# Source degrees of the first edge list from a key column of the row sums, in a one-core graph kernel

**Profile.** One profiled execution on the slowest core, in us unless ns is written; L12 is line 12 of the kernel. 1 busy time (PEld: TensorE's weight loads), 2 busy tenths in 40 slices (PEclk: granted clock), 3 DMA queues, 4 the chain that ended last, 5 costly groups with the idle time before them and its releaser, 6 DMA issues. The chain is left out here.

```text
span 7102.0 us, 61605 instructions
## 1 busy us (share of the span) xinstructions
PE 3702.1 (52%) x15984; PEld 2719.3 (38%) x15984; DVE 3381.3 (48%) x6423; ACT 775.8 (11%) x1790; POOL 3452.9 (49%) x3683
## 2 busy tenths in 40 slices
PE   0001111111111649599899856666655555656896
PEld 0000000000000216499878633434344444435785
DVE  9843222222222984688862445555543333346313
ACT  8100000000000042200022300000000000003232
POOL 2767777777676000000601266666666666650353
PEclk9999999999999999799999977777877777676898
DMA  4333333333332000088900233333333333322224
GB/s 110 98 91 96 92 96 92 97 92 96 92 95 84 0 2 1 1 291 279 318 18 1 68 89 89 92 90 90 91 90 89 91 89 89 89 80 77 64 72 153
DMA packets 572489, 662.15 MB, mean 93 GB/s; under 512 B 197300, under 2 KB 430580, under 8 KB 571918
## 3 DMA queue, kind: packets, MB, share of 16 engines
q0 software_dynamic: 140640, 350.92, 16.5%
q1 hardware_dynamic: 294296, 198.59, 9.9%
q10 hardware_dynamic: 137238, 108.92, 5.2%
HBM read 518.48 MB, written 139.66 MB: 93 GB/s over the span
## 5 line engine op out<-in xcount | busy, mean ns | idle before, releaser
L1784 POOL DMA_INDIRECT rows<-projected_rows,pw_in x1564 | 1497.8, 958 | 887.6 <-issue 439.1
L2043 PE MATMUL pg<-rows,hot 128*125 x3328 | 1120.0, 482 | 912.0 <-DVE agg L1796 395.9
L708 POOL DMA_INDIRECT rows_by_src_a<-ring,pos_src x1216 | 1187.7, 977 | 482.4 <-issue 475.5
L1059 PE MATMUL pqkv<-hots 128*126 128x450 bf16 x1042 | 458.6, 595 | 1506.3 <-issue 952.9
L2043 PEld LDWEIGHTS pg<-rows,hot 128*125 128x125 f32 x3328 | 736.7, 236 | 1283.0 <-issue 1172.4
L1796 DVE TENSOR_TENSOR agg<-agg,pg 125x256 f32 x832 | 347.5, 418 | 1190.8 <-remote 752.3
L1059 PEld LDWEIGHTS pqkv<-hots 128*126 128x126 bf16 x1042 | 193.0, 216 | 1772.6 <-issue 1036.2
L734 DVE TENSOR_TENSOR hots<-pctx,src_low 128x1800 bf16<-128x1800 f32 x131 | 264.8, 2022 | 962.2 <-remote 704.3
L1208 POOL DMA_INDIRECT z_rows<-in_L_gnn_z_in,z_idx x50 | 70.1, 1402 | 1100.8 <-ACTq L1168 1065.7
L1870 DVE SCALAR_TENSOR_TENSOR hot<-pw_in,m_block_first,g_numbers 128x250 f32<-128x250 f32 x832 | 393.0, 472 | 119.7 <-issue 75.5
L734 DVE TENSOR_TENSOR hots<-pctx,XT 128x1800 bf16<-128x1800 f32 x131 | 264.0, 2015 | 316.0 <-remote 250.1
(11 more groups left out here) (484 smaller groups left out, 5824.6 us busy)
## 6 DMA issues: line engine op xcount, KB each, us to landing
ring<-in_edge_attr SPq DMA_DIRECT2D x142, 704.0 KB
XT<-rows_by_src_a ACTq DMA_DIRECT2D x252, 387.0 KB, 3.9
win<-rows_by_src_b SPq DMA_DIRECT2D x112, 387.0 KB
rows<-projected_rows,pw_in POOLq DMA_INDIRECT x1564
rows_by_src_a<-ring,pos_src POOLq DMA_INDIRECT x1216
XT<-moe_results SPq DMA_DIRECT2D x25, 448.0 KB
e_w<-in_L_ffn_W SPq DMA_DIRECT2D x16, 512.0 KB
R<-in_x SPq DMA_DIRECT2D x1, 5600.0 KB
```

What stands on the lines that cost most here:

```text
L708: pool.indirect_dma_start(rows_a_d if c < CA else rows_b_d, bass.IndirectOffsetOnAxis(ap=pos_src[:, c:c + 1].bitcast(U32), axis=0), ring4[ ...
L1059: mm = pe.matmul(pqkv[0:ABREAST * HI, which, 0:ABREAST * LOW], hots[:, o + LO + j * HI:o + LO + (j + ABREAST) * HI], hots[:, o + j * LOW:o ...
L1784: pool.indirect_dma_start(rows[:, (2 * (g % RU) + r) * D:(2 * (g % RU) + r + 1) * D], None, proj_d, bass.IndirectOffsetOnAxis(ap=pairs_of( ...
L2043: mm = pe.matmul(pg[0:P, s % 4, 0:D], hot[:, ((s % 4) * 2 + r) * P:((s % 4) * 2 + r + 1) * P], rows[:, bass.ds(place_of(codes[g]) % RU * ( ...
```

**Starting point.**

| what | value |
|---|---|
| timed runs, median | 5616.68 us |
| span of the profiled execution (the only time on record for it) | 7102.0 us |
| busy share of the span: PE, DVE, ACT, POOL | 52%, 48%, 11%, 49% |
| counting steps on DVE: first start, last start (trace) | 582.1, 2534.3 us |
| one counting step after the scatter's end (trace, at 2311.77 and 2314.30 us) | 2.53 us |
| DVE's second comparison of a step (L737) | 0.67 us |
| GpSimd's last scatter; mix; windows of the first list (trace) | about 2305; 2536 to 2960; 2960 to 3327 us |
| windows of the second list and projection | 3327 to 3596 us |
| GpSimd's key copies (L696), 143 of them: busy, idle before | 31.1, 61.2 us |

**Task.**

```python
src, dst = edge_index
in_deg  = minimum(segment_sum(ones, dst, 6250), 511)
out_deg = minimum(segment_sum(ones, src, 6250), 511)
edge_proj = edge_attr @ W_sum + b_sum                 # 128 -> 256
sum3d = segment_sum(edge_proj, src, 6250)
x + z_in[in_deg] + z_out[out_deg] + cent_term + vor_term + sum3d
# then: attention mix, feed-forward on the top half, and a second layer
# (edge gather from src to dst, linear attention mix, mixture of experts)
```

**Change tried.** Sources are stored as keys plus 1, and the tables of the windows' first nodes are raised by 1 with them. The window products change places: the one-hot is the weight and the 129 columns of the window, key included, are the moving data, so `acc` holds a node on a partition and its 129th column the sum of keys. After the first list's windows that column, divided by the node's own key and rounded, is the node's number of edges in the first list. The digits then count only the second list's sources (29 steps instead of 131) and all targets. The z_out index is made after the windows. `acc` is transposed tile by tile before the projection, and b_sum comes in as a product with one row of degrees.

```diff
-                ch.step(dve.tensor_scalar(base[...], ps[...], float(P), None, ALU.mult))
+                ch.step(dve.tensor_scalar(base[...], ps[...], float(P), 1.0, ALU.mult, ALU.add))
...
-    ACC = (NT + 1) * P
-    acc = XT[:, 0:ACC]
+    SUMS = ED + 1
+    ACC = (NT + 1) * SUMS
+    acc = XT[0:P, 0:ACC]
...
-        GROUPS = [(c, min(GROUP, EF + 1 - c)) for c in range(0, EF + 1, GROUP)]
+        GROUPS = [[(c, min(GROUP, -(-(EF + 1 - c) // ABREAST) * ABREAST)) for c in range(first, EF + 1, GROUP)] for first in (CA, 0)]
...
+            pool.iota(node_i[:], pattern=[[P, NT]], base=1, channel_multiplier=1).then_inc(nodes_made, 1)
...
-                pool.tensor_copy(ring4[:, h, 0:count, ED], pair_w[:, n * HC:n * HC + count, 0]).then_inc(keys_put, 1)
+                pool.tensor_scalar(ring4[:, h, 0:count, ED], pair_w[:, n * HC:n * HC + count, 0], 1.0, None, ALU.add).then_inc(keys_put, 1)
...
-            dve.wait_ge(counted_to, 2 * len(GROUPS))
+            dve.wait_ge(counted_to, STEPS)
...
-            ch.step(dve.tensor_scalar(z3[:, :, 1], deg_out[:], float(MAX_DEGREE - 1), None, ALU.min))
...
-                dve.scalar_tensor_tensor(out=Rt(t), in0=b_sum[:], scalar=deg_out[:, t:t + 1], in1=Rt(t), op0=ALU.mult, op1=ALU.add).then_inc(r_raised, 1)
...
-                tile = acc[:, bass.ds(b * P, P)]
-                dve.tensor_tensor(tile, tile, pqkv[:, g % 4, 0:P], ALU.add).then_inc(a_added, 1)
+                tile = acc[:, bass.ds(b * SUMS, SUMS)]
+                dve.tensor_tensor(tile, tile, pqkv[0:P, g % 4, 0:SUMS], ALU.add).then_inc(a_added, 1)
...
+            dve.wait_ge(a_added, NWA)
+            dve.wait_ge(nodes_made, 1)
+            ch.step(dve.tensor_copy(deg_a[:], node_i[:]))
+            ch.step(dve.reciprocal(deg_a[:], deg_a[:]))
+            ch.step(dve.tensor_tensor(deg_a[:], acc.rearrange("p (t c) -> p t c", c=SUMS)[:, 0:NT, ED], deg_a[:], ALU.mult))
+            ch.step(dve.tensor_scalar(deg_a[:], deg_a[:], MAGIC, -MAGIC, ALU.add, ALU.add))
+            ch.step(dve.tensor_tensor(deg_out[:], deg_out[:], deg_a[:], ALU.add))
+            ch.step(dve.tensor_scalar(z3[:, :, 1], deg_out[:], float(MAX_DEGREE - 1), None, ALU.min))
...
-                    mm = pe.matmul(pqkv[:, g % 4, 0:P], a_win(g)[:, r * (ED + 1):r * (ED + 1) + ED], a_hot(g)[:, r * P:(r + 1) * P],
+                    mm = pe.matmul(pqkv[0:P, g % 4, 0:SUMS], a_hot(g)[:, r * P:(r + 1) * P], a_win(g)[:, r * (ED + 1):(r + 1) * (ED + 1)],
                                    start=(r == 0), stop=(r == R1 - 1))
...
-            def project(t, u, i):
-                if later(t):
-                    at(pe, y_added, t - 1, passed["pe"])
-                pe.matmul(py[0:P, u, 0:D], acc[:, bass.ds(t * P, P)], w_sum[:], start=True, stop=True).then_inc(y_ready, 1)
-
-            each_tile(project)
+            def turn(t):
+                if t >= 2:
+                    pe.wait_ge(acc_stored, 2 * (t - 1))
+                pe.transpose(pt[:, t % 2, 0:P], acc[:, t * SUMS:t * SUMS + ED], ident[0:P, 0:P])
+                pe.transpose(pt[0:1, t % 2, 128:128 + P], deg_out[:, t:t + 1], ident[0:P, 0:P]).then_inc(acc_turned, 1)
+
+            def project(t):
+                u = t % 2
+                pe.wait_ge(acc_stored, 2 * (t + 1))
+                if t >= 2:
+                    pe.wait_ge(y_added, t - 1)
+                pe.matmul(py[0:P, u, 0:D], accT[:, u * TS:u * TS + P], w_sum[:], start=True, stop=False)
+                pe.matmul(py[0:P, u, 0:D], accT[0:1, u * TS + 128:u * TS + 128 + P], b_sum[:], start=False, stop=True).then_inc(y_ready, 1)
+
+            for t in range(NT):
+                turn(t)
+                if t:
+                    project(t - 1)
+            project(NT - 1)
+
+        @block.scalar
+        def _(act):
+            for t in range(NT):
+                ...
+                act.copy(accT[:, u * TS:u * TS + P], pt[:, u, 0:P]).then_inc(acc_stored, 1)
+                act.copy(accT[0:1, u * TS + 128:u * TS + 128 + P], pt[0:1, u, 128:128 + P]).then_inc(acc_stored, 1)
```

More of the change, by code:

```diff
@@ L258, in sort_dve @@
             if base is not None:
-                ch.step(dve.tensor_scalar(base[:, q * h:(q + 1) * h], ps[:, 1 + q, 0:h], float(P), None, ALU.mult))
+                ch.step(dve.tensor_scalar(base[:, q * h:(q + 1) * h], ps[:, 1 + q, 0:h], float(P), 1.0, ALU.mult, ALU.add))
         for q, bank in ((0, 3), (1, 0)):
@@ L366, in program @@
     z_idx = sbuf(s12, "z_idx", [128, NT * 2], I32)
+    deg_out = sbuf(s12, "deg_out", [P, NT])
     src_f, dst_f = XT[:, 0 * EC:1 * EC], XT[:, 1 * EC:2 * EC]
@@ L541, in program @@
         nvec = sbuf(ctx, "nvec", [P, 2 * NT])
-        b_sum = sbuf(ctx, "b_sum", [P, D])
         gamma = sbuf(ctx, "gamma", [P, D])
@@ L546, in program @@
         LO, STEP = GROUP * LOW, GROUP * (LOW + HI)
-        GROUPS = [(c, min(GROUP, EF + 1 - c)) for c in range(0, EF + 1, GROUP)]
+        GROUPS = [[(c, min(GROUP, -(-(EF + 1 - c) // ABREAST) * ABREAST)) for c in range(first, EF + 1, GROUP)] for first in (CA, 0)]
+        STEPS = sum(len(groups) for groups in GROUPS)
         dst_digits = XT[:, 5 * EC:6 * EC].bitcast(BF16)
@@ L552, in program @@
         cv = hots[0:P, 4 * D:12 * D].bitcast(F32)
-        deg_out = sbuf(ctx, "deg_out", [P, NT])
+        node_i = sbuf(ctx, "node_i", [P, NT], I32)
+        deg_a = sbuf(ctx, "deg_a", [P, NT])
         grown, shift, norm_ready = sbuf(ctx, "a_grown", [P, NT]), sbuf(ctx, "a_shift", [P, NT]), sem("norm_ready")
@@ L586, in program @@
         chunk_sums, chunk_summed = ctxn[:, 128:192], sem("chunk_summed")
-        weights_in, mix_w_in, v_ones = sem("weights_in"), sem("mix_w_in"), sem("v_ones")
+        weights_in, mix_w_in, v_ones, nodes_made = sem("weights_in"), sem("mix_w_in"), sem("v_ones"), sem("nodes_made")
         ring_in = [sem(f"ring_in{h}") for h in range(RINGS)]
@@ L607, in program @@
         ctxn_ready, ctxt_ready, ctxt_in, wmix_ready, wmix_in = (sem(s) for s in ("ctxn_ready", "ctxt_ready", "ctxt_in", "wmix_ready", "wmix_in"))
-        o_ready, o_read, o_normed, r_raised = (sem(s) for s in ("o_ready", "o_read", "o_normed", "r_raised"))
+        o_ready, o_read, o_normed = (sem(s) for s in ("o_ready", "o_read", "o_normed"))
         RC, A_WINS, A_HOTS = R1 * (ED + 1), 8, 4
@@ L645, in _ @@
                 sp.dma_start(wcv[:, j * D:(j + 1) * D], bcast_rows(v, P)).then_inc(weights_in, 16)
-            sp.dma_start(b_sum[:], bcast_rows(a["L0_gnn_b_sum"], P)).then_inc(weights_in, 16)
             sp.dma_start(gamma[:], bcast_rows(a["L0_mix_gamma"], P)).then_inc(weights_in, 16)
@@ L720, in split_digits @@
             def split_digits():
[L722 to L725, removed]
+                for keys, (high, low), first in ((src_f, digits[0], CA), (dst_f, digits[1], 0)):
+                    whole, part, rest, keys = (x[:, first:EC] for x in (split, high, low, keys))
+                    ch.step(dve.tensor_scalar(whole, keys, -(LOW - 1) / 2, 1.0 / LOW, ALU.add, ALU.mult))
+                    ch.step(dve.tensor_scalar(part, whole, MAGIC, -MAGIC, ALU.add, ALU.add))
+                    ch.step(dve.scalar_tensor_tensor(out=rest, in0=part, scalar=-float(LOW), in1=keys, op0=ALU.mult, op1=ALU.add))
             def onehots(high, low, which):
-                for t, (c, width) in enumerate(GROUPS):
-                    n = t + which * len(GROUPS)
+                for t, (c, width) in enumerate(GROUPS[which]):
+                    n = t + which * len(GROUPS[0])
                     o = n % SLOTS * STEP
@@ L816, in _ @@
             ch.step(dve.tensor_scalar(z3[:, :, 0], deg_in[:], float(MAX_DEGREE - 1), None, ALU.min))
-            ch.step(dve.tensor_scalar(z3[:, :, 1], deg_out[:], float(MAX_DEGREE - 1), None, ALU.min))
             layer_stats(dve, ch, Rt)
-            dve.wait_ge(weights_in, 128)
+            dve.wait_ge(weights_in, 112)
             ch.step(dve.tensor_tensor(shift[:], mean[:], rstd[:], ALU.mult))
@@ L920, in add_mix @@
                 ch.step(dve.tensor_tensor(o, o, gamma[:].unsqueeze(1).to_broadcast([P, WIDE, D]), ALU.mult))
-                dve.wait_ge(r_raised, (i + 1) * WIDE)
                 ch.step(dve.tensor_tensor(r, r, o, ALU.add))
@@ L1059, in count @@
                         mm = pe.matmul(pqkv[0:ABREAST * HI, which, 0:ABREAST * LOW], hots[:, o + LO + j * HI:o + LO + (j + ABREAST) * HI],
-                                       hots[:, o + j * LOW:o + (j + ABREAST) * LOW], start=(c + j == 0), stop=True, skip_group_check=True)
+                                       hots[:, o + j * LOW:o + (j + ABREAST) * LOW], start=(t + j == 0), stop=True, skip_group_check=True)
                     mm.then_inc(counted_to, 1)
@@ L1173, in program @@
         w_sum = sbuf(ctx, "w_sum", [128, D])
+        b_sum = sbuf(ctx, "b_sum", [1, D])
+        accT = sbuf(ctx, "accT", [128, 2 * TS])
         ZU, Z_FROM = 6, 10
@@ L1177, in program @@
         py = psum(ctx, "py", 2)
+        pt = psum(ctx, "pt", 2)
```

(25 more changed lines are left out.)

**Effect.** Slower: a run takes 2.0% more time than it did.

The changed kernel takes 5733.41 us (median of 4 runs, 5727.51 to 5736.13) against 5616.47 us: the ratio is 1.0205, 95% interval 1.0192 to 1.0217, so 117 us slower. The profiled execution spans 5731.3 us and took 5733.18 us.

What follows compares the result with a forecast made beforehand. GpSimd's scatter was taken to bind the first section, so the removed counting gained nothing; the tail's +35 us and the windows' +5 summed to +40, giving 5655 us, range 5370 to 5675.

Steps and rivals of the forecast that it cites:

- The removed counting is worth nothing: First section: the 102 counting steps removed (258 us) and 24 us of b_sum additions lie off the path.
- VectorE's waits in the counting: Counting beside the scatter: 704 and 250 us of idle time ending "remote", taken mostly for an effect of profiling.
- The slack of about 300 us: First section: VectorE's first-list windows end near 2010 us, GpSimd's scatter about 2305, leaving VectorE about 300 us.
- The sum that explained the recorded span: Whole span: closing the first section earlier saves 1020 us, the gather's GpSimd idle time 448; 1470 of 1485.
- The time of the last scatter: First section: GpSimd's scatter, busy and idle, lasts to about 2305 us and closes the section.
- The tail's pace by TensorE's passes: Tail projection: a tile goes from 0.66 to 1.37 us, +35 us over 50 tiles if ScalarE's copies hide.
- The inner split: Tail, per tile: four transposing passes at 0.45 us and four of 256 columns at 0.92 us.
- The keys: GpSimd's scatter: the key's added 1 keeps the same 143 GpSimd instructions, with no cost in the sum.
- The windows of 129 columns: Second list's windows: 129 columns add 3% of its PE time, about 5 us.

**Why the prediction was right in direction and wrong in size.**

The forecast was 39 us slower; measured were 117. The main cause is the new tail, the projection of the row sums tile by tile: from its first addition to its last it took 115.5 us in the changed kernel, against 32 with the old projection. Put into the kernel before by itself it cost 88 us, and without its row of degrees and the product with b_sum the changed kernel lost 83 of the 117. The second cause is the addition on GpSimd in place of a copy: by itself it cost 30 us.

**The removed counting is worth nothing: right.** The prediction took VectorE's waits in the counting for an effect of profiling and held that GpSimd's scatter ends the section. With all counting steps put back the changed kernel took 5723.75 us, no more than without them, and in the changed kernel's trace the counting has no idle time. The slack of about 300 us was right in size and not in place: the prediction put all of it between the end of the first list's windows and the end of the scatter. In a clean trace with the old counting (the kernel before with the keys plus 1) VectorE waited 151.8 us before the first window, for rows that the scatter had yet to bring, and after its last addition (2084.9 us) 151 us more passed until the last scatter started (2235.5). The sum that explained the recorded span of 7102 us, 1485 over the timed runs, fitted as a whole, which was in part luck, and was off in its parts. It put 1020 us on the first section and 448 on the gather. Against a clean trace (the kernel before with the new tail alone) the second list's windows began 1136 us later in that recording (3373.3 us against 2237.7), and the gather took 2319 us against 1982, 338 more. The time of the last scatter, about 2305 us, came from the same recording; in the clean trace it starts at 2221.4.

**The tail's pace by TensorE's passes: right at one clock, wrong over the tail.** The prediction said 1.37 us a tile, 50 times, +35 us. While the granted clock was 1.00 a tile took 1.42 us, so the 49 steps from the first addition to the last would be 70 us; the old tail's took 32 (0.66 a tile), which makes +38. The inner split was wrong though, and its errors nearly cancelled: it gave the two transpositions of a tile two passes each, 0.45 us in all, and the trace shows one each; it gave the two products 0.92 us, and they took 1.14 (0.52 and 0.62). But the step that failed is the clock: the sum took passes at the full clock for the whole tail. The granted clock fell to 0.50 some 17 us in, each later tile took 2.61 us, and those steps took 115.5 us. That is 46 us beyond the term; by the same count the fall cost 34 us in the trace with the counting put back and 53 in that with the new tail alone. Without the row of degrees the clock stayed at 1.00 and the tail took 35 us. Why the clock falls stays open. That it can be 0.50 under a busy TensorE stood in the trace of the kernel before (6450 to 6500 us, shown in the last section), and the prediction didn't use it.

**The keys: wrong.** The prediction said that adding 1 keeps the same 143 GpSimd instructions, and so costs nothing. It counted instructions and not what each one costs next to its neighbours, on the very engine that it had named as the bound. Between the copies a unit of 11 columns took 14.08 us at the median, and 14.24 with the additions; the scatter's end came 14 us later, and the gather, whose instructions the change doesn't touch, took 11 us more. These 25 us are what the traces show of the 30.

**The windows of 129 columns: a small term, and still too large.** The prediction gave them +5 us. From the first to the last one-hot the second list's 112 windows took 167.0 us with 129 columns and 166.5 with 125.

The sum is then 38 for the tail at the full clock, 46 for the clock, and 30 for the keys: 114 of 117 us.

**What to carry to other kernels.**

When a profiled span stands far above the timed runs, find the waits that the program doesn't explain and redo the critical path without them, before anything on a waiting engine is called worth removing. On the engine that binds, price the new instruction by the interval of its whole loop, neighbours included; "the same number of instructions" is no price. And a stretch of dense TensorE work is to be priced at both levels of the clock that the traces show: here a tile took 1.42 us at the one and 2.61 at the other. A product over a single row is no small term either: it took 0.62 of a tile's 1.42 us, more than the product over 128 rows beside it.

**What the runs showed of the hardware that I had not expected.**

The clock fell under a busy TensorE. In the three traces with the full new tail (the changed kernel, the kernel before with that tail alone, and the changed kernel with the counting put back) TensorE was 95 to 98% busy before the fall (16.14 of 17 us, 7.64 of 8, 29.49 of 30), yet the granted clock went from 1.00 to 0.50 after about 17, 8 and 31 us, and stayed there to the tail's end. In the two traces whose tail has no row of degrees (the old projection, and the changed kernel without that row) it stayed at 1.00 through 35 us that were as busy (93 to 95%). Which of the parts that come with the row goes with the fall, the product over one row, the transposition of one column or ScalarE's copy, was not tried by itself.

The row is not needed for a half clock under load. In a later stage that the change doesn't touch, made of transpositions and of products over 128 rows with 8 columns each, TensorE was busy all the time at 0.50, in the trace of the kernel before (first line) as in that of the changed kernel (second):

```profile
6450.00:6500.00 50.00, 50.00 (x249) 50.00 (x250) 49.42 (x68) 12.08 (x21) 0.00 (x0) 0.50 0.00 1
...
5080.00:5130.00 50.00, 50.00 (x250) 50.00 (x250) 48.72 (x79) 11.87 (x21) 0.00 (x0) 0.50 0.00 1
```

There the clock was low before the stretch began, so these rows show a clock that did not rise, not one that fell.

The Trainium skill, in "TensorE: Matmul & The Clock Gate", section "Part 1: The HAM clock gate", says that the gate has two states, half and full rate, and the rows agree (0.50 and 1.00, 2.61 and 1.42 us a tile). The same section puts the lower state down to an idle or cold engine; the rows here show it in an engine that the trace calls busy.

An indirect DMA costs GpSimd a little more in a kernel that uses the addition: in the gather 957 ns at the median against 947, for the same instruction, over 600 us after the last of the additions. The busy time of the 1564 is 1510.0 us with the keys alone and 1498.3 with the tail alone; no run told what makes the difference.
